# Turning the experts' gathered rows with SBUF transfers and VectorE block transposes instead of TensorE

**Profile.** The page is one execution under the profiler, slowest core; times in us unless marked ns, Lnnn a source line. Parts: engine busy times, 40 slices in busy tenths (PEclk is TensorE's granted clock), DMA queues, the critical chain, the costliest instruction groups (busy, mean ns, idle before and its releaser), DMA issues.

```text
span 2940.2 us, 54691 instructions
## 1 busy us (share of the span) xinstructions
PE 2803.2 (95%) x18643; PEld 2534.8 (86%) x18643; DVE 1595.6 (54%) x3765; ACT 1298.2 (44%) x2765; POOL 1169.1 (40%) x1550
## 2 busy tenths in 40 slices
PE   4499999999999999989999995999999999999999
PEld 3389899999999989878888884998999998999988
DVE  8744545454454545447878875444545454545453
ACT  5644434444444434334444444444434343444443
POOL 3754444544444534310111113453444443444533
PEclk8699999999999999999999997999999999999999
DMA  7552323232323312121121014323323232323212
GB/s 249 194 128 35 82 37 80 42 78 40 83 57 63 87 30 44 32 61 31 59 68 51 31 46 118 64 44 76 84 38 80 43 84 32 82 42 80 44 30 35
DMA packets 155114, 197.23 MB, mean 67 GB/s; under 512 B 15536, under 2 KB 127024, under 8 KB 154928
## 3 DMA queue, kind: packets, MB, share of 16 engines
q0 software_dynamic: 62688, 87.11, 17.7%
q1 hardware_dynamic: 81952, 97.30, 10.1%
q10 hardware_dynamic: 10288, 10.38, 1.0%
HBM read 124.32 MB, written 78.79 MB: 69 GB/s over the span
## 4 chain that ended last, share of the span: by engine, by line
PE 52%; DVE 3%; issue 1%; ACT 0%; DMA 0%; POOL 0%; DVEq 0%; ACTq 0%; POOLq 0%
PE e_ps L103 8%; PE e_ps L105 8%; PE e_ps L104 8%; PE e_psy L1215 5%; PE mi_qk L1470 3%; PE e_ps L1215 3%; PE e_psy L1217 3%; PE mi_sc L1486 2%; PE mi_yo L1506 2%; PE e_ps L1217 2%; PE mi_xv L1476 2%; PE mi_yo L1533 2%; DVE mi_prob L1651 1%; PE e_psx L1201 1%; PE mi_kv L1520 1%; PE mi_yo L1497 1%
## 5 line engine op out<-in xcount | busy, mean ns | idle before, releaser
L1318 DVE TENSOR_TENSOR e_h_lo<-e_hid,e_h_hi 128x384 fp32r<-128x384 f32 (+1 forms) x640 | 384.2, 600 | 399.3 <-ACT e_h_hi L1279 399.3
L1315 DVE TENSOR_TENSOR e_hid<-e_ps,e_gate 128x384 f32<-128x384 f32 (+1 forms) x640 | 381.7, 596 | 362.8 <-ACT e_gate L1275 362.8
L1279 ACT ACTIVATE e_h_hi<-e_hid 128x384 fp32r<-128x384 f32 (+1 forms) x640 | 357.0, 558 | 424.1 <-DVE e_hid L1315 423.6
L1275 ACT ACTIVATE e_gate<-e_ps 128x384 f32<-128x384 f32 (+1 forms) x640 | 334.1, 522 | 395.7 <-PE e_ps L105 394.8
L103 PE MATMUL e_ps<-e_xT_hi,c_wa 128*128 128x384 f32 (+1 forms) x1280 | 450.1, 352 | 2.5 <-DVE e_xT_lo L1307 2.5
L103 PE MATMUL e_ps<-e_xT_hi,e_wb 128*128 128x384 f32 (+1 forms) x1280 | 452.1, 353 | 0.0
L105 PE MATMUL e_ps<-e_xT_hi,e_wb 128*128 128x384 f32 (+1 forms) x1280 | 450.9, 352 | 0.0
L104 PE MATMUL e_ps<-e_xT_lo,e_wb 128*128 128x384 f32 (+1 forms) x1280 | 450.9, 352 | 0.0
L104 PE MATMUL e_ps<-e_xT_lo,c_wa 128*128 128x384 f32 (+1 forms) x1280 | 448.6, 350 | 0.0
L105 PE MATMUL e_ps<-e_xT_hi,c_wa 128*128 128x384 f32 (+1 forms) x1280 | 448.5, 350 | 0.0
L464 POOL DMA_INDIRECT c_xrow<-normed_rows,e_token x320 | 347.7, 1086 | 153.3 <-POOL e_token L1104 76.9
(11 more groups left out here) (302 smaller groups left out, 4740.8 us busy)
## 6 DMA issues: line engine op xcount, KB each, us to landing
c_raw<-w SPq DMA_DIRECT2D x204, 256.0 KB, 5.6
normed_rows<-r_xn SPq DMA_DIRECT2D x8, 1056.0 KB, 7.0
normed_rows<-mi_xn SPq DMA_DIRECT2D x8, 1056.0 KB, 4.8
x<-x ACTq DMA_DIRECT2D x8, 1024.0 KB, 11.8
out<-mi_x SPq DMA_DIRECT2D x8, 1024.0 KB, 5.3
r_xin<-x SPq DMA_DIRECT2D x7, 1024.0 KB, 11.0
c_raw<-x SPq DMA_DIRECT2D x7, 1024.0 KB, 9.1
c_xrow<-normed_rows,e_token POOLq DMA_INDIRECT x320
```

The source lines that it names most:

```text
L1275: act.activation(gate[:, f % 2, 0:n], ps1[f % 2][:, 0:n], ACT.Silu).then_inc(gated, 1)
L1279: act.activation(h[0][:, f, 0:n], hid[:, f % 2, 0:n], ACT.Copy).then_inc(h_high, 1)
L1315: dve.tensor_tensor(hid[:, f % 2, 0:n], ps3[f % 2][:, 0:n], gate[:, f % 2, 0:n], ALU.mult).then_inc(hid_ready, 1)
L1318: dve.tensor_tensor(h[1][:, f, 0:n], hid[:, f % 2, 0:n], h[0][:, f, 0:n].bitcast(F32), ALU.subtract).then_inc(h_ready, 1)
```

**Timings so far.**

- median of 3 runs: 2943.25 us (2941.36 to 2943.51)
- the profiled execution's own time: 2941.91 us
- its span in the trace: 2940.2 us
- TensorE busy: 2803.2 us (95%)
- VectorE busy: 1595.6 us (54%)
- ScalarE busy: 1298.2 us (44%)
- GpSimd busy: 1169.1 us (40%)
- mean granted TensorE clock: 0.979 of full speed
- mean DMA rate: 67 GB/s

**Computes.**

```python
h = silu(xe @ W1) * (xe @ W3)      # xe: slots x 256, W1, W3: 256 x 1024
ye = h @ W2                        # W2: 1024 x 256
out[token] += weight * ye          # weight: the router's, times 0.5 in the kernel
```

**Patch.**

- In the first two tiles of a phase TensorE still turns the rows. It now does so with four matmuls against the identity for each block of 128x128, each of which takes 32 features to 32 partitions of the result (`tile_position`); before, it was one transpose instruction.
- In all others SyncE issues 16 transfers from `xrow` to a new tile `spread`, each of which moves a 32-slot by 64-feature part of every 128 slots to other partitions (runs of 64 numbers, 256 bytes). VectorE then transposes the 32x32 blocks within partitions, from `spread` into `turned` (one instruction for 128 slots), and the split into high and low parts reads `turned` instead of `psx`.
- The gather for the next tile waits for these transfers instead of the turn on TensorE.
- The order of the features on partitions becomes that of the 32-blocks, so the first two matrices of the weights are loaded in that order, each piece by four transfers instead of one.
- SyncE issues an expert's weight load after the transfers of the big tiles; before, it issued the load as soon as the raw buffer was free.
- `ybank` has the two banks of `psx` in place of two of the banks of h, and two waits of TensorE on VectorE go with that.
- In an expert's first tile VectorE makes the low part of a piece of weights one block later than before.
- Two pairs of semaphores of the setup are merged into one pair (left out below).

```diff
@@ -38,6 +38,9 @@
 H = 16
 HD = D // H
 HH = P // HD
+SQ = 32
+TURN_AT = 5
+QUARTERS = P // SQ
 BIG, SMALL = 4, 3
 UPE = CAP // P
 MIN_UNITS, GAP = 13, 15
...
@@ -658,22 +659,29 @@
     for q in range(PIECES):
         if q * PIECE < W2AT:
             kk, col = divmod(q * PIECE, 2 * F)
-            src = pick(w1 if col < F else w3)[kk * P:(kk + 1) * P, col % F:col % F + PIECE]
-            dst = piece(raw, q)
+            for i in range(QUARTERS):
+                row = i * KD * SQ + kk * SQ
+                sp.dma_start(piece(raw, q)[i * SQ:(i + 1) * SQ, :],
+                             pick(w1 if col < F else w3)[row:row + SQ, col % F:col % F + PIECE]).then_inc(raw_loaded[q], 16)
         else:
             row = (q * PIECE - W2AT) // D * P
             src = pick(w2)[row:row + PIECE // D * P, :].rearrange("(k p) d -> p k d", p=P)
             dst = piece(raw, q).rearrange("p (k d) -> p k d", d=D)
-        sp.dma_start(dst, src).then_inc(raw_loaded[q], 16)
+            sp.dma_start(dst, src).then_inc(raw_loaded[q], 16)
+
+
+def raw_words(q):
+
+    return 16 * QUARTERS if q * PIECE < W2AT else 16
 
 
 def wait_raw(eng, raw_loaded, n, q=None):
 
     if q is None:
         for q in range(PIECES):
-            eng.wait_ge(raw_loaded[q], 16 * (n + 1))
+            eng.wait_ge(raw_loaded[q], raw_words(q) * (n + 1))
     else:
-        eng.wait_ge(raw_loaded[q], 16 * (n + 1))
+        eng.wait_ge(raw_loaded[q], raw_words(q) * (n + 1))
 
 
 def route_phase(nc, k, attention, x_in, xn_out, x1_out, out, slot_token, w, slot_a, raw, raw_loaded, ahead,
@@ -1025,6 +1033,8 @@
         y_weight = m.sb("y_weight", [P, BIG])
         xrow, x_loaded = ahead.xrow, ahead.rows_loaded[phase]
         m.sb("space_x", [P, SPACE_X])
+        spread = m.sb("spread", [P, BIG * QUARTERS, KD * SQ])
+        turned = m.sb("turned", [P, KD, WIDE])
         xT = [m.sb("xT_hi", [P, KD, WIDE], F32R), m.sb("xT_lo", [P, KD, WIDE], F32R)]
         gate = m.sb("gate", [P, 2, WIDE])
         hid = m.sb("hid", [P, 2, WIDE])
@@ -1032,14 +1042,16 @@
         yrow = m.sb("yrow", [P, BIG, D])
         ps1 = [m.ps(f"ps1_{b}") for b in range(2)]
         ps3 = [m.ps(f"ps3_{b}") for b in range(2)]
-        ybank = [m.ps("psy_0"), m.ps("psy_1"), ps1[1], ps3[1]]
         psx = m.ctx.enter_context(nc.psum_tensor(name + "psx", [P, KD, WIDE], F32))
+        ybank = [m.ps("psy_0"), m.ps("psy_1"), psx[:, 0], psx[:, 1]]
 
         token_ready = m.sem("token_ready")
         next_held = m.sem("next_held")
         held = m.sem("held")
         y_meta = m.sem("y_meta")
         x_turned = m.sem("x_turned")
+        x_spread = m.sem("x_spread")
+        x_squared = m.sem("x_squared")
         x_high = m.sem("x_high")
         x_ready = m.sem("x_ready")
         h_made = m.sem("h_made")
@@ -1055,6 +1067,7 @@
         w_high = m.sem("w_high")
         w_low = m.sem("w_low")
         WORDS = 16 * BIG
+        SPREADS = 16 * QUARTERS * QUARTERS
 
         def counts(eng, e):
             return (eng.value_load(table.first[0:1, bass.ds(e, 1)], min_val=0, max_val=E * MAX_TILES),
@@ -1084,12 +1097,28 @@
         with nc.Block(no_gpsimd_drain=True) as block:
             @block.sync
             def _(sp):
+                def next_rows(g, subs):
+                    wait_alone(sp, x_loaded, WORDS * g + 2 * WORDS, k.passed)
+                    wait_alone(sp, x_squared, g + 1, k.passed)
+                    for i in range(QUARTERS):
+                        for j in range(QUARTERS):
+                            rows = xrow[i * SQ:(i + 1) * SQ, 0:subs, j * KD * SQ:(j + 1) * KD * SQ]
+                            blocks = spread[j * SQ:(j + 1) * SQ, i:i + QUARTERS * (subs - 1) + 1:QUARTERS, :]
+                            sp.dma_start(blocks, rows).then_inc(x_spread, 16)
+
                 load_expert(sp, w, 1, raw, raw_loaded)
-                with sp.Fori(0, E - 2) as e:
-                    sp.wait_ge(w_low, PIECES * (e + 2))
-                    load_expert(sp, w, e + 2, raw, raw_loaded)
-                sp.wait_ge(w_low, PIECES * E)
-                load_expert(sp, w, 0, raw, raw_loaded)
+                for e in range(E):
+                    f, big, small = counts(sp, e)
+                    if e > 0:
+                        next_rows(f, following(SMALL, True))
+                    with sp.Fori(0, big) as t:
+                        next_rows(sp.snap(f + 1 + t), following(BIG, False))
+                    if e < E - 1:
+                        sp.wait_ge(w_low, PIECES * (e + 2))
+                        load_expert(sp, w, (e + 2) % E, raw, raw_loaded)
+                    number = sp.snap(f + 1 + big)
+                    with sp.Fori(0, small) as t:
+                        next_rows(sp.snap(number + t), following(SMALL, False))
                 wait_raw(sp, raw_loaded, loaded + E - 2)
                 if phase == 0:
                     sp.wait_ge(w_low, PIECES * (E + 1))
@@ -1100,7 +1129,7 @@
             def _(pool):
                 def gather(at, g):
 
-                    wait_alone(pool, x_turned, KD * g + 2 * KD, k.passed)
+                    wait_alone(pool, x_spread, SPREADS * g + SPREADS, k.passed)
                     pool.tensor_copy(token[:], slot_token[:, bass.ds(at, BIG)]).then_inc(token_ready, 1)
                     wait_alone(pool, token_ready, g + 1, k.passed)
                     wait_alone(pool, next_held, g + 2, k.passed)
@@ -1191,16 +1220,20 @@
 
             @block.tensor
             def _(pe):
-                pe.nop().then_inc(x_turned, KD)
                 pe.nop().then_inc(y_made, 1)
 
-                def turn(n_loaded, subs):
-                    pe.wait_ge(x_loaded, n_loaded)
+                def turn(n, subs):
+                    pe.wait_ge(x_loaded, WORDS * n)
                     for half in range(KD):
                         for sub in range(subs):
-                            ins = pe.transpose(psx[:, half, sub * P:(sub + 1) * P],
-                                               xrow[:, sub, half * P:(half + 1) * P], k.ident[:])
+                            for i in range(QUARTERS):
+                                at = (i * KD + half) * SQ
+                                ins = pe.matmul(psx[i * SQ:(i + 1) * SQ, half, sub * P:(sub + 1) * P],
+                                                xrow[:, sub, at:at + SQ], k.ident[:], start=True, stop=True,
+                                                tile_position=(0, i * SQ))
                         ins.then_inc(x_turned, 1)
+                    pe.wait_ge(x_turned, KD * n)
+                    pe.nop().then_inc(x_spread, SPREADS)
 
                 def tile(e, s, subs, first, at, g):
                     both = slots[s]
@@ -1222,24 +1255,24 @@
                     pe.wait_ge(x_ready, g + 1)
                     for f in range(KF):
                         pe.wait_ge(hid_ready, KF * g + f + 1)
-                        if f == 1:
-                            pe.wait_ge(y_kept, BIG * g + 2 * BIG - 1)
                         for ps, base in ((ps1[f % 2], 0), (ps3[f % 2], F)):
                             for kk in range(KD):
                                 ins = mm3(pe, ps[:, 0:n], wt(kk * 2 * F + base + f * P),
                                           (xT[0][:, kk, 0:n], xT[1][:, kk, 0:n]), kk == 0, kk == KD - 1)
                         ins.then_inc(h_made, 1)
-                    turn(WORDS * g + 2 * WORDS, following(subs, first))
+                        if first and e == 0 and f == TURN_AT:
+                            turn(2, following(subs, first))
                     pe.wait_ge(y_kept, BIG * g + 2 * BIG)
                     for f in range(KF - 1):
                         pe.wait_ge(h_ready, KF * g + f + 1)
                         second(f, 0)
-                    pe.wait_ge(hid_ready, KF * g + KF + 2)
-                    for f in range(2):
+                    if first and e == 0:
+                        pe.wait_ge(x_ready, 2)
+                    for f in range(3):
                         second(f, 2)
                     pe.wait_ge(h_ready, KF * g + KF)
                     second(KF - 1, 0).then_inc(y_made, 1)
-                    for f in range(2, KF):
+                    for f in range(3, KF):
                         ins = second(f, 2)
                     ins.then_inc(y_made, 1)
                     if subs == BIG:
@@ -1260,10 +1293,8 @@
                     wait_raw(act, raw_loaded, e + loaded - 1, q)
                     act.activation(split_piece(slots[1 - s][:, 0], q), piece(raw, q), ACT.Copy).then_inc(w_high, 1)
 
-                def high_x(n, width):
-                    for half in range(KD):
-                        act.wait_ge(x_turned, n + half)
-                        act.activation(xT[0][:, half, 0:width], psx[:, half, 0:width], ACT.Copy).then_inc(x_high, 1)
+                def high_x(src, half, width):
+                    act.activation(xT[0][:, half, 0:width], src[:, half, 0:width], ACT.Copy).then_inc(x_high, 1)
 
```

(69 more changed lines are left out.)

**Forecast.** The prediction took TensorE to bound the kernel in the expert phases and summed 2943 - 54 (turns removed) + 10 (kept turns) + 5 (stalls) to about 2904 us; it predicted 2903 us, range 2880 to 2945 us.

**After the run.** Faster: a run takes 1.8% less time than it did.

The changed kernel takes 2889.03 us (median of 4 runs, 2887.63 to 2890.01), the kernel before on the same chip 2942.31 us (2941.11 to 2943.51). The ratio is 0.9821, with a 95% interval of 0.9809 to 0.9832: 53.3 us, or 1.8%, faster. The profiled execution has a span of 2887.4 us against 2940.2 us, so the two traces hold 52.8 us of the difference.

A forecast was written before the change was run, and what follows sets the result against it.

The forecast's parts named there:

- The size of the removed work: In the expert phases 544 of TensorE's 572 turns go, at about 0.10 us apiece: minus 54 us.
- "Nothing" for the rest of the change: Result banks of their own free TensorE from a wait that shows no idle time in the profile: nothing.
- has half of its time free: In the expert phases VectorE, busy for 48%, gets some 1 to 2 us more per tile and has room for it.
- The kept turns: In both phases' first two tiles, 28 turns become 112 matmuls at 0.1 to 0.2 us each: plus 8 to 20 us.
- The hiding of the new work: GpSimd's gather can start about 5.8 us earlier per tile, which roughly pays for the 16 transfers.
- the 5.8 us of waiting: GpSimd waits 145.7 us in 25 tiles, 5.8 us each, for TensorE's turn before it gathers.
- the 6 to 10 us assumed: Estimate for the 16 transfers of 256-byte runs in a tile, before VectorE wants them: 6 to 10 us.
- The 5 us allowed for stalls around weight loads: A small tile leaves the least room; single stalls around weight loads were allowed plus 5 us.
- The other side: Gather, 16 transfers and block transposes outlast a small tile; some 40 tiles lose 2 us or more each; slower, chance 0.13.
- the 2970 us named for it: Time near which the kernel ends if VectorE waits in front of its part of h in some 40 small tiles.
- The sum: The whole kernel's forecast time: 2943 - 54 + 10 + 5, about 2904 us.

**Why the prediction was right, and where it was off.**

**The main cause of the measured outcome**, 53.3 us less, is the time that TensorE no longer spends on transposes. From 200 to 1250 us and from 1850 to 2850 us it is busy all the time at a granted clock of 1.00, before and after, and the 544 transposes stood in its path. Leaving them out of the kernel before, with nothing else changed, brought small tiles from 25.63 to 24.98 us and big ones from 33.76 to 32.89 us, exactly the lengths in the changed kernel; putting them back into the changed kernel as extra work cost 60.4 us (2949.4 us).

**The size of the removed work was forecast as 54 us, from 0.10 us for each transpose.** The price is 0.109 us: the distance of 0.79 us for eight leaves out that the first product behind a turn is also 0.08 us late. So 544 of them cost 59 to 60 us when put back. Taken out alone they gave back only 54 us (40 x 0.65 + 24 x 0.87 + 14 x 0.51, by the tile lengths of the kernel without turns), as in the first tiles of the 14 later experts TensorE then waited for VectorE, which the turn had partly covered. That the number agreed is luck: two errors in it cancelled.

**"Nothing" for the rest of the change was wrong.** This is the step that failed most: the forecast priced the result banks at nothing and did not price the order of VectorE's work in an expert's first tile at all. With the turns left out alone, first tiles took 25.57 us; in the changed kernel 24.98 us. Those 14 x 0.59 are 8.3 us of gain. The new order is needed for it: going back to the old order in the changed kernel cost 20.7 us (2909.7 us), since with the block transposes VectorE then needs 2.55 us for a block of h there, 0.59 us of them a wait for ScalarE, and TensorE only 2.08 us. The claim that VectorE "has half of its time free" was an average over tiles and did not hold in these. The result banks and the third block of the second result that TensorE now does ahead of the last low part were in that kernel too and did not prevent the loss. How the 8.3 us divide is open: by the trace without turns the third block alone could be worth 0.35 us of the 0.59 us in a tile, an estimate, and it was not tried by itself.

**The kept turns were forecast at plus 8 to 20 us, 10 in the sum.** They cost 9.5 us, but not by the means named, which was 0.1 to 0.2 us for each of 112 matmuls: with plain transposes instead of the matmuls the kernel took 2886.1 us, only 3.0 us less. The 32 matmuls of the second turn stand in the trace as 64 instructions in 1.95 us, 0.06 us for a matmul. The other 6.5 us are, but for 0.4, waits that the trace shows: TensorE reads the counts of the first expert only after its own transposes have ended (1.35 and 1.15 us), it waits at the end of the second turn (0.56 us in each phase), and it waits for the second tile's low parts before it writes results into the shared banks (1.26 us in each phase). So this number, too, came out by luck. The Trainium skill, TensorEngine Tiling (Array Packing), section "Gotcha 2: Feature Incompatibilities", states that column tiling and the transpose mode exclude each other on trn2 for fp32 input. No run here tries the two together; the trace shows the price of going without the transpose mode, two instructions for each 128x32 piece where a plain transpose of 128x128 shows one.

**The hiding of the new work held.** GpSimd starts the gather of a small tile of the second loop 4.2 us earlier than before, less than the 5.8 us of waiting on which the forecast rested, as it then waits longer for the results (144.7 us instead of 36.9 us from 400 to 1100 us). The 16 transfers take 10.2 to 12.0 us to issue, mostly 10.3 (one every 0.64 us), and 0.9 to 2.3 us more until the last packet ends. No row stood behind the 6 to 10 us assumed, and they were too few. VectorE still never waited for the transfers. The 5 us allowed for stalls around weight loads were not needed.

**The other side was nearer than its chance of 0.13 may suggest.** Its mechanism, transfers too long for a small tile, came true as soon as there were 24 transfers instead of 16: 2972.7 us, near the 2970 us named for it. The forecast missed why the room is small. Gather and transfers share `xrow` and wait for each other: with 32 transfers this ring took 30.85 us, of which 10.3 us are the 16 extra issues, so it takes about 20.6 us in a tile of 24.98, an estimate.

**The sum:** 54 + 8.3 - 9.5 is 52.8 us, against 54 - 10 - 5 = 39 in the forecast. The time of 2903 us was 14 us too high, inside its range: 8.3 us from the first tiles, 5 us from stalls that did not come.

**What to carry to other kernels.**

When one engine is busy all through a stage, price a piece of its work by the distance between starts, with the first instruction behind it included, and move the piece if the other engines' rings still fit into the shorter tile. Check those rings in the tightest tile, not by the average busy share: here the ring of gather and transfers through one buffer had some 4 us to spare, and VectorE in each expert's first tile none, at 2.08 us for a block of h like TensorE. An engine that waits for a partner inside a block can take independent work in that gap; this order alone kept 20.7 us here.

**What the runs showed of the hardware.**

- The issue of a transfer from SBUF to SBUF took SyncE 0.60 us whether it moved 24 or 32 KB in runs of 256 bytes (median 600 ns of 1248), and one started every 0.64 us. The last packet ended 0.9 to 2.3 us behind the last issue. So the 16 issues, and not the bytes, set the length of the transfers. The Trainium skill, DMA: Bandwidth & Descriptors, section "Why small descriptors are slow (HBM only)", says that transfers between SBUF and SBUF don't pay the penalty of small descriptors; the trace does not speak against it, but no run here has larger runs beside them.
- A float32 transpose of 128x128 is shown with 272 ns, but in a row of others one starts every 0.109 us (544 put back: 60 us). A duration in the profile is not a price.
- VectorE's transpose of 32x32 blocks took 435 ns for 128x256 float32.
